# Step tables beside the read-back, one-hots on other engines and deeper gathers in a four-layer graph network

## The edit

Five things. The second half of `tables` moves behind the scatter into `load_and_tabulate`, where ScalarE's queue reads the record heads and the nodes meanwhile. The wait for the clearing of the records moves from the end of the count to just ahead of the first scatter. The one-hots of the source for the degree (`hot`) are made by ScalarE as relu(1 - (src - i)^2), not by one VectorE compare. In `adjacency`, of the three one-hots of a step that VectorE made, the bf16 source one is now a ScalarE copy of its f32 one, three of the four weighted ones go to GpSimd, and the bf16 destination ones are one wide compare for four steps. In L3 the ring of gathered rows is eight groups deep, and VectorE writes the indices six groups ahead.

```diff
-        tables(nc, k, count, total, gbase)      # all tables
+        tables(nc, k, count, total)             # only up to gbase, gblk, ends
         place_records(...)
-        load_meta(nc, c, locals())
-        load_nodes(nc, x, xs)
+        load_and_tabulate(nc, locals())
...
-                    sp.wait_ge(s_fill, 16)      # end of the count stage
+                pool.wait_ge(s_fill, 16)        # ahead of the first scatter
+def load_and_tabulate(nc, S, k):
...
+            @block.scalar
+            def _(act):
+                for i in range(0, NT, NT // 8):
+                    act.dma_start(meta[:, i:i + NT // 8, :], rec3[:, i:i + NT // 8, 0:META]).then_inc(s_meta, 16)
+                body, tail = node_view(x)
+                act.wait_ge(s_z, 1)
+                act.dma_start(xs[:, 0:N // P, :], body).then_inc(s_x, 16)
+                act.dma_start(xs[0:N % P, N // P, :], tail).then_inc(s_x, 16)
+                act.wait_ge(s_meta, 8 * 16)
+                act.wait_ge(s_x, 32)
+            # sync, tensor, vector: key table, its round trip through device
+            # memory and the four pieces of 352 steps, as in tables() before
# place_records
-                    nc.vector.tensor_tensor(hot[:, u], local, names, ALU.is_equal)
+                    for j in range(BC):
+                        ins = nc.scalar.activation(dist[:, j, :], iota[0:EP, :], ACT.Square, scale=-1.0,
+                                                   bias=src_in_block[:, bass.ds(n * BC + j, 1)])
+                    ins.then_inc(s_dist, 1)
+                    act.wait_ge(s_dist, n + 1)
+                    nc.scalar.activation(hot[:, u], dist[:], ACT.Relu, bias=1.0, scale=-1.0).then_inc(s_hota, 1)
# adjacency
+                def take(n, u):                 # GpSimd
+                    nc.gpsimd.tensor_copy(scal[:, u % 2], step_dw[:, bass.ds(n * SU, SU), :]).then_inc(s_scal, 1)
...
+                    for j in range(1, SU):
+                        ins = nc.gpsimd.tensor_scalar(wd[:, u, j, :], iota[:], scal[:, u % 2, j, 0:1],
+                                                      scal[:, u % 2, j, 1:2], ALU.is_equal, ALU.mult)
+                    ins.then_inc(s_wd, 1)
...
                     nc.scalar.activation(os_[:, u], dist[:], ACT.Relu, bias=1.0, scale=-1.0).then_inc(s_osa, 1)
                     act.wait_ge(s_osa, n + 1)
+                    nc.scalar.copy(os_b[:, u], os_[:, u]).then_inc(s_osb, 1)
...
+                    if hot:
+                        dst = step_dw[:, bass.ds(n * SU, SU), 0:1].to_broadcast([P, SU, P])
+                        nc.vector.tensor_tensor(od_b[:, u], dst, names, ALU.is_equal)
+                        at = bass.ds(n * SU, 1)
+                        nc.vector.tensor_scalar(wd[:, u, 0, :], iota[:], step_dw[:, at, 0], step_dw[:, at, 1],
+                                                ALU.is_equal, ALU.mult).then_inc(s_hot, 1)
                     for j in range(SU):
-                        if hot:                 # od_b, os_b, wd of step j
...
# kgat_edges
-        ns = q.sb("ns", [P, 4, GT, 2 * F + 1])
+        ns = q.sb("ns", [P, DEEP, GT, 2 * F + 1])          # DEEP = 8
-                    if later(n, 4):
-                        pool.wait_ge(s_agg, n - 3)
-                    nc.gpsimd.tensor_copy(idx[:, u, :], meta[:, bass.ds(n * GT, GT), 0]).then_inc(s_idx, 1)
+                    if later(n, DEEP):
+                        pool.wait_ge(s_agg, n - DEEP + 1)
                     pool.wait_ge(s_idx, n + 1)
...
+                    if live(i + AHEAD):                    # VectorE, AHEAD = 6
+                        take_rows(i + AHEAD, (u + AHEAD) % DEEP)
```

More of the change, by code:

```diff
@@ L101, in build @@
         negbig = c.sb("negbig", [P, 1])
-        meta = c.sb("meta", [P, NT, META])
         gblk = c.sb("gblk", [1, NGA], I32)
         degree = c.sb("degree", [P, NB])
+        ends = c.sb("key_ends", [NB, NB])
+        gbase = c.sb("block_starts", [NB, 1])
         steps = top.enter_context(ExitStack())
@@ L293, in tables @@
 @own_semaphores
-def tables(nc, S, k, count, total, gbase):
+def tables(nc, S, k, count, total):
     iota, part, ones = k["iota"], k["part"], k["ones"]
-    gblk, step_tile, step_place = k["gblk"], k["step_tile"], k["step_place"]
-    src_base, carry, key_dram = k["src_base"], k["carry"], k["key_dram"]
+    gblk, ends, gbase = k["gblk"], k["ends"], k["gbase"]
     with ExitStack() as st:
@@ L303, in tables @@
         rowi = q.sb("rows_int", [NB, 1], I32)
[L304 to L308, removed]
         groups = q.sb("groups", [NB, NGA])
         ga = q.sb("group_sum", [NB, NGA])
[L311 to L318, removed]
+        ps = q.ps("tab_ps", [P, 2, 512])
         v, s_it = S("tables_dve"), S("tables_iota")
-        s_row, s_rowps, s_tab = S("rows_ready"), S("rows_summed"), S("keytab_ready")
-        s_wrote, s_bykey, s_mine, s_vals = S("keytab_stored"), S("bykey_ready"), S("step_keys"), S("step_values")
+        s_row, s_rowps = S("rows_ready"), S("rows_summed")
         with nc.Block() as block:
@@ L324, in _ @@
             def _(pool):
[L325 to L334, removed]
+                nc.gpsimd.iota(groups[:], [[GE, NGA]], base=0, channel_multiplier=0,
+                               allow_small_or_imprecise_dtypes=True).then_inc(s_it, 1)
             @block.tensor
@@ L338, in _ @@
                 pe.wait_ge(s_row, 1)
-                nc.tensor.matmul(ps[0:NB, 7, 0:1], above[:], rows[:, 0:1], start=True, stop=True).then_inc(s_rowps, 1)
+                nc.tensor.matmul(ps[0:NB, 1, 0:1], above[:], rows[:, 0:1], start=True, stop=True).then_inc(s_rowps, 1)
                 pe.wait_ge(s_row, 2)
[L341 to L350, removed]
+                nc.tensor.matmul(ps[0:1, 0, 0:NGA], ones[0:NB, 0:1], ga[:], start=True, stop=True).then_inc(s_rowps, 1)
             @block.vector
@@ L366, in _ @@
                 dve.wait_ge(s_row, 1)
-                ch(nc.vector.tensor_copy(gbase[:], ps[0:NB, 7, 0:1]))
+                ch(nc.vector.tensor_copy(gbase[:], ps[0:NB, 1, 0:1]))
                 ch(nc.vector.tensor_tensor(rows[:, 1:2], gbase[:], rows[:, 0:1], ALU.add))
-                dve.wait_ge(s_it, 3)
+                dve.wait_ge(s_it, 1)
                 nc.vector.tensor_scalar(ga[:], groups[:], rows[:, 1:2], None, ALU.is_ge).then_inc(s_row, 1)
+                ch(nc.vector.tensor_scalar(ends[:], ends[:], gbase[:], None, ALU.add))
@@ L371, in _ @@
                 dve.wait_ge(s_rowps, 2)
-                nc.vector.tensor_scalar(gblk[:], ps[0:1, 6, 0:NGA], float(NB - 1), None, ALU.min)
-                ch(nc.vector.tensor_scalar(ends[:], ends[:], gbase[:], None, ALU.add))
+                nc.vector.tensor_scalar(gblk[:], ps[0:1, 0, 0:NGA], float(NB - 1), None, ALU.min)
+@own_semaphores
+def load_and_tabulate(nc, S, k):
+    iota, part, ones = k["iota"], k["part"], k["ones"]
+    step_tile, step_place = k["step_tile"], k["step_place"]
+    src_base, carry, key_dram = k["src_base"], k["carry"], k["key_dram"]
+    ends, gbase, meta, xs, x = (k[n] for n in ("ends", "gbase", "meta", "xs", "x"))
+    rec3 = k["rec_dram"].rearrange("(t p) r -> p t r", p=P)
+    with ExitStack() as st:
+        q = Ctx(nc, st, "steps_")
+        above = q.sb("above", [NB, NB])
+        rows = q.sb("rows", [NB, 1])
+        first_key = q.sb("first_key", [NB, 1])
+        starts, first, last, nst, pend = (q.sb(n, [NB, NB]) for n in ("starts", "first", "last", "nst", "pend"))
+        ti = q.sb("tab_int", [NB, 2, NB], I32)
+        empty = q.sb("empty", [NB, NB])
+        keytab = q.sb("keytab", [NB, NB, KV])
+        bykey = q.sb("bykey", [KP, KCH, KV])
+        steps = q.sb("steps", [P, KW])
+        after = q.sb("after", [KP, KW])
+        mine = q.sb("mine", [KP, KCH, KW])
+        fin = q.sb("fin", [P, 3, KW])
+        lane = q.sb("lane", [1, KW // STRIPS, STRIPS])
+        ps = q.ps("tab_ps", [P, 8, 512])
+        v, s_it = S("steps_dve"), S("steps_iota")
+        s_row, s_rowps, s_tab = S("steps_rows"), S("steps_summed"), S("keytab_ready")
+        s_wrote, s_bykey, s_mine, s_vals = S("keytab_stored"), S("bykey_ready"), S("step_keys"), S("step_values")
+        s_meta, s_x, s_z = S("meta_in"), S("nodes_in"), S("nodes_cleared")
+        with nc.Block() as block:
+            @block.gpsimd
+            def _(pool):
+                for t, pat in ((steps, [[1, KW]]), (lane, [[0, KW // STRIPS], [1, STRIPS]])):
+                    nc.gpsimd.iota(t[:], pat, base=NB * P * NB if t is lane else 0, channel_multiplier=0,
+                                   allow_small_or_imprecise_dtypes=True).then_inc(s_it, 1)
+            @block.scalar
[8 more added lines that the diff above has]
+                act.wait_ge(s_x, 32)
+            @block.sync
+            def _(sp):
+                sp.wait_ge(s_tab, 1)
+                sp.dma_start(key_dram.rearrange("(d s) v -> d s v", d=NB), keytab[:]).then_inc(s_wrote, 16)
+                sp.wait_ge(s_wrote, 16)
```

(116 more changed lines are left out.)

38 lines of the change are left out of this document (13 added, 25 removed).

## What the kernel has to compute

```python
h = relu(layernorm(x)); x += selu(gatv2(h, edges, 6 heads))       # L0
h = relu(layernorm(x)); x += mlp(ssgc(h, row, col, w))            # L1
h = relu(layernorm(x)); x += sage(h, src, dst)                    # L2
h = relu(layernorm(x)); x += kgat(h, edges, edge_attr)            # L3
# L1: deg = segment_sum(w, row) + 1;  w' = dinv[row] * w * dinv[col]
#     ten times: h = segment_sum(w'[:, None] * h[col], row)
# L3: e = leaky_relu(sum(h_dst * tanh(h_src + edge_attr), -1) / 8)
#     alpha = exp(e - max_dst) / sum_dst;  h_neigh = segment_sum(h[src] * alpha, dst)
#     out = leaky_relu((h + h_neigh) @ W1.T + b1 + (h * h_neigh) @ W2.T + b2)
```

## Baseline

| | us |
|---|---|
| median of 3 runs | 8556.23 (8541.93 to 8562.81) |
| the profiled execution's own time | 8575.71 |
| its span in the profile | 8573.9 |
| count of keys, from the start to the scan of the counts | 0 to 109 |
| scan and all tables, to the first work of the scatter stage | 109 to about 284 |
| of these, from `ends` on (line 374) | 154.6 to about 284 |
| scatter of the records | about 284 to 1575 |
| idle of ScalarE around the read-back of heads and nodes | 105.0 |
| adjacency blocks: first to last store issued | 4461.7 to 5829.9 |
| L3 over its 220 groups | about 7220 to 8520 |

### Its profile

The page is one execution under the profiler, slowest core; times in us unless marked ns, Lnnn a source line. Parts: engine busy times, 40 slices in busy tenths (PEclk is TensorE's granted clock), DMA queues, the critical chain, the costliest instruction groups (busy, mean ns, idle before and its releaser), DMA issues. The chain is left out here.

```text
span 8573.9 us, 143891 instructions
## 1 busy us (share of the span) xinstructions
PE 6617.9 (77%) x32563; PEld 4272.2 (50%) x32672; DVE 5258.8 (61%) x15804; ACT 2515.3 (29%) x5657; POOL 3760.5 (44%) x4332
## 2 busy tenths in 40 slices
PE   3777777389999999999956666666888777777777
PEld 2677767245555555555535555553333324555554
DVE  6444444288888888888869999992010113444443
ACT  1000000133333333333314444440000003444443
POOL 0588888267777777777600000000000005666664
PEclk9655566589999999999965555558999887877786
DMA  4122222632232333223304444447777473444445
GB/s 150 29 42 42 42 41 42 54 95 85 85 86 83 87 84 86 85 84 87 81 26 135 135 135 135 135 135 304 283 279 294 161 192 102 114 110 107 109 113 71
DMA packets 1110310, 974.07 MB, mean 114 GB/s; under 512 B 472217, under 2 KB 995754, under 8 KB 1088609
## 3 DMA queue, kind: packets, MB, share of 16 engines
q1 hardware_dynamic: 891617, 668.16, 26.0%
q0 software_dynamic: 122880, 258.93, 12.5%
q10 hardware_dynamic: 95744, 46.16, 1.9%
HBM read 715.81 MB, written 256.22 MB: 113 GB/s over the span
## 5 line engine op out<-in xcount | busy, mean ns | idle before, releaser
L1827 POOL CAST kgate_idx<-meta 128x4 int32 (+1 forms) x220 | 43.0, 195 | 2921.9 <-POOLq L86 2813.9
L576 POOL DMA_INDIRECT edge_records<-place_rec,place_placei x800 | 1034.9, 1294 | 418.0 <-issue 414.3
L938 POOL DMA_INDIRECT gate_glr<-gat_gl,gate_idx x880 | 1053.0, 1197 | 237.2 <-issue 221.1
L1831 POOL DMA_INDIRECT kgate_ns<-kgat_nodes,kgate_idx x880 | 852.4, 969 | 387.7 <-issue 202.5
L1140 DVE CUSTOM_DVE_ANT_0 gate_junk<-gate_b,gate_mask 128x512 bf16<-128x512 f32 x1320 | 874.8, 688 | 129.3 <-PE gate_b L1030 128.8
L1476 PE MATMUL prop_ps<-prop_ab,prop_g 128*64 128x512 f32 (+1 forms) x3500 | 747.7, 567 | 153.4 <-DMA prop_ab<-adjacency 146.6
L1035 PE MATMUL gate_a<-gate_msg,gate_oh 128*128 128x390 f32 x1760 | 711.0, 506 | 117.6 <-DVE gate_msg L1129 117.6
L1332 PE MATMUL adj_ps<-adj_os,adj_wd 128*128 128x128 f32 x2816 | 710.5, 434 | 0.0
L1022 PE MATMUL gate_s<-gate_oht,gate_grb 128*128 128x512 f32 x1320 | 677.5, 595 | 0.0
L1279 ACT ACTIVATE adj_dist<-iota,adj_src 128x128 f32<-128x128 f32 x1408 | 449.8, 390 | 745.2 <-DVE adj_sum L1318 684.5
L1318 DVE SCALAR_TENSOR_TENSOR adj_sum<-adj_sum,carry,adj_ps 128x256 f32<-128x256 f32 x1408 | 654.9, 465 | 0.5
(11 more groups left out here) (319 smaller groups left out, 12461.9 us busy)
## 6 DMA issues: line engine op xcount, KB each, us to landing
prop_ab<-adjacency SPq DMA_DIRECT2D x169, 1600.0 KB, 7.6
adjacency<-adj_sum SPq DMA_DIRECT2D x1056, 128.0 KB, 2.1
kgate_dlrow<-kgate_dst_by_tile SPq DMA_DIRECT2D x220, 256.0 KB
adjacency<-adj_sum ACTq DMA_DIRECT2D x352, 128.0 KB, 2.1
gate_grb<-gat_gr SPq DMA_DIRECT2D x220, 192.0 KB, 2.5
sagee_rows<-adjacency SPq DMA_DIRECT2D x25, 1600.0 KB, 12.4
edge_records<-empty SPq DMA_DIRECT2D x1, 30192.0 KB, 104.7
kgate_er<-edge_records SPq DMA_DIRECT2D x220, 128.0 KB
```

Source lines behind the costliest of these rows:

```text
L576: nc.gpsimd.indirect_dma_start(out=rec_dram, out_offset=bass.IndirectOffsetOnAxis(ap=placei[:, u, j:j + 1], axis=0), in_=rec[:, u, j, :], ...
L938: nc.gpsimd.indirect_dma_start(out=glr[:, u, j, :], out_offset=None, in_=gl_dram, in_offset=bass.IndirectOffsetOnAxis(ap=idx[:, u, j:j + 1 ...
L1831: nc.gpsimd.indirect_dma_start(out=ns[:, u, j, 0:2 * F], out_offset=None, in_=nd_dram, in_offset=bass.IndirectOffsetOnAxis(ap=idx[:, u, j: ...
```

## Timing with the edit

The kernel now needs 5.1% less time.

| | us |
|---|---|
| after, median of 4 runs | 8125.96 (8115.78 to 8131.71) |
| before, median of 4 runs | 8558.17 (8541.93 to 8562.81) |
| ratio, 95% interval | 0.9487 (0.9474 to 0.95) |
| span of the profiled execution after | 8129.9 |

The account below looks back on a forecast made before the run. Barriers pass each touched stage's gain to the whole; adjacency's pace moves from VectorE to ScalarE. 8556 - 225 - 70 - 90 - 17 - 150 = 8004 us, plus 25 for contention: 8030 us, range 7920 to 8170.

Parts of the forecast that it names:

- L3: Layer L3: a group falls from about 5.85 us to 5.15, with four descriptors at 0.95 plus 0.30 us; minus 150 us.
- The rival by which TensorE's clock sets L3 and nothing is gained: L3 part of the strongest slower case: no gain there; whole case about 8650 us, slower given 0.03.
- Adjacency: Adjacency stage, 352 batches: VectorE paces at 3.9 us a batch before, 3.25 us after the change; minus 225 us.
- ScalarE becomes the pace at about 3.2 us a batch: Adjacency: distances 1.3, 0.63, copy about 0.55, store issue 0.4 and waits make ScalarE slowest, above VectorE's about 2.9 us.
- GpSimd's one-hots: Adjacency: GpSimd's three one-hots need about 2.4 us a batch, by its compares of 0.60 us in layer L0.
- The contention for which 25 us were set aside: Contention between GpSimd and VectorE: 25 us added to the summed 8004 us, giving 8030.
- the strongest rival: VectorE holds up GpSimd's one-hots, batch 4.7 us (plus 280), L3 gains nothing: about 8650 us; slower given 0.03.
- Scatter: Scatter: without VectorE's wide source one-hot stretching a GpSimd descriptor, 0.7 us a batch comes back; minus 70 us.
- Tables: Tables: 129 us behind the key table's start run beside the 105 us read-back; minus 90 if its round trip isn't held up much.
- Clearing: Count: the clearing no longer holds it up; of 23 us idle, minus 17 us.

## Review

### Why the total was met and two of its terms were not

**Main cause.** Half of the 432 us comes from L3, where GpSimd gathers four descriptors per group. Before, a group took 6.3 us, since GpSimd also copied the indices and waited for its own copy, and stood when its ring of four groups was full. Both had to go: with only the ring put back to four groups the kernel took 8275.6 us and with only the index copy put back on GpSimd 8268.8 us, against 8126.0 with both changes. Of L3's 216 us each brought about a third by itself (65 and 71 us), and both together 80 us more than that. GpSimd now gathers a group in 5.15 us (1133 us for 220), which is its four descriptors of 0.975 us and 0.30 us behind each. The stage takes 44 us more than that, for the groups that are still in the ring when the last gather is issued.

**L3: right in mechanism, too small in size (forecast -150, measured -216).** The forecast took 5.15 us a group, and GpSimd's gathers run at just that. The stage before was mis-sized: it took 1394 us, 6.3 us a group, and not 5.85. The rival by which TensorE's clock sets L3 and nothing is gained did not come true: GpSimd waited 14 us in all for TensorE.

**Adjacency: wrong (forecast -225, measured -61).** The step that failed is "ScalarE becomes the pace at about 3.2 us a batch". ScalarE's queue did fill up, but its price was too low, and SyncE, which issues three of the four stores and fills up too, was put at nothing. ScalarE's stream of instructions takes 3.72 us a batch and never waits for another engine: 2.32 us from one store to the next load (four distances, the relu, the start of the copy, which runs on beside the load), 0.46 for the load of the store's place, and 0.94 for the checks and the store, where the forecast had 0.4. SyncE's stream takes 3.72 us too: 0.91 us for the load of three places and 2.81 us for the rest, the same 2.81 as before the change, when the load took 1.09 in a batch of 3.89. Its stores leave 6.2 us behind the sums, where they left 0.3 to 0.6 us behind them before.

Neither could have been relieved alone. With two of ScalarE's four distances left out, ScalarE waited again, SyncE fell 8.4 us behind, VectorE waited for the stores' slots, and the stage took 1308.8 us against 1306.9. With the fourth store moved to SyncE, and ScalarE relieved of it, it took 1399.8 us. With 0.62 us of work added to each batch on ScalarE it took 1396.6 us, 0.25 us a batch more. GpSimd and VectorE are cleared: without a third of GpSimd's one-hots the stage took 1308.5 us, and VectorE stood idle for 0.49 us a batch until products came. Which of the two queues leads is open, as their loads change length from kernel to kernel: ScalarE's took 0.29 us before, 0.46 in the changed kernel and 0.28 with the work added, SyncE's 1.09, 0.91 and 1.17. No run separates how much of a load is a wait, and for what.

Even a free store path would have left the forecast short: VectorE's round (0.61, 0.29 and four sums in 2.32 us) is 3.2 us, not 2.9, as four sums one behind the other are 0.58 us apart and not 0.5.

**GpSimd's one-hots: mis-sized.** "About 2.4 us" for three took the 0.60 us of a compare with one operation. With two operations (compare and multiply) one takes 0.787 us in the median and 0.967 in the mean, about 3.4 us a batch with its copy and gaps (3.72 less the 0.36 that it waited for products). The contention for which 25 us were set aside, and which the strongest rival feared at 4.7 us a batch, is real: with VectorE's wide compare of two operands in SBUF replaced by four narrow ones the mean fell to 0.819 us. It cost nothing here, since GpSimd was not the pace: the kernel took 8129.1 us with the narrow ones.

**Scatter: right (forecast -70, measured -84).** The degree one-hot of 1.24 us on VectorE had stretched one descriptor per batch from 1.18 to as much as 2.36 us. With it on ScalarE the mean of 800 descriptors fell from 1294 to 1189 ns, and 800 times the difference is the gain of the stage. No run put this compare back alone; the four narrow compares of the adjacency stage show the same effect on another pair of instructions. The Trainium skill's page "SBUF — State Buffer", section "SBUF: two separate sides", says that a VectorE instruction with two inputs in SBUF and a GpSimd instruction that reads SBUF take the same pair of ports by an exclusive lock. The traces agree: GpSimd's one-hots took 0.786 us in the mean beside VectorE's sums alone, one of whose inputs is in PSUM, and 1.35 us where the wide compare and the one-hot behind it ran beside them.

**Tables: right in mechanism, too large (forecast -90, measured -64).** The tables hide the read-back fully, but before the change the read-back took 77 us and not 105: the 105 us of idle ScalarE also held the ends of the stages beside it. The round trip of the key table, with the read-back's small packets beside it, made VectorE wait 12.8 us instead of 3.7.

**Clearing: right (forecast -17, measured -22).** The scan of the counts starts at 87.3 us instead of 109.3, and the first scatter, at 151.6 us, does not wait for the clearing, which lands 104.8 us after its issue.

The forecast of 8030 us lay 96 us below the measured 8126, which is inside the range, and in part that is luck, because misses offset each other. Its terms add up to -552 us, the five stages measured to -447 (the two profiled executions differ by 444 us, the medians by 432): 164 us were missed in the adjacency stage and 26 in the tables, while L3 gave 66 more, the scatter 14 and the count 5. The 25 us kept back for contention took up part of the rest.

### What to carry to other kernels

When the pace-setting engine of a stage is relieved, price every stream that works once per batch before you take the next engine's busy time as the new pace, the register loads, checks and store issues in its own queue and in the queues that compute nothing too: the page doesn't count them as busy, and can put them down as a wait for another engine. The lag between a result and the issue of its store, batch by batch, shows such a queue falling behind; whether the others wait for its stores has to be looked up besides. And where a gather is both slow to issue and short of slots, undo one remedy at a time before crediting either: here each alone brought about a third of what both did.

### What the runs showed of the hardware

Loads of registers from SBUF have no fixed price. On SyncE, three places a batch in the changed kernel, four with all stores on SyncE, and three with the spare copy ahead of ScalarE's distances (ns, min/median/max):

```profile
L1274 SPq TENSOR_LOAD <-step_place x352: 672/901/1600, 4277.4 to 5592.4; - x176
```

```profile
L1274 SPq TENSOR_LOAD <-step_place x352: 297/310/598, 4277.4 to 5685.2; - x176
```

```profile
L1275 SPq TENSOR_LOAD <-step_place x352: 670/1260/1341, 4280.6 to 5685.4; - x176
```

In the third, SyncE had the same instructions as in the changed kernel, and only ScalarE had more to do. SyncE's lag behind the sums stayed at 6.0 us or more there, though the batch took 3.97 us and SyncE had managed 3.72. So a part of this load is itself a wait that goes with what the rest of the stage does. What it waits for stays open; no run separates it. The Trainium skill's page "DMA: Bandwidth & Descriptors", section "Latency and other measured facts", gives a floor of about 600 ns for such a load; here four places came in 297 ns and ScalarE's single one in 283, so the measurement decides.

TensorE's granted clock in L3 was the higher the shorter the stage: 0.78 before, 0.80 with the ring undone and 0.83 with the index copy undone, 0.89 with both halves.
